# Graph attention stack on eight cores: the leaky slope in ScalarE's eviction, attention columns kept with the features, edge terms transposed

## The edit

The leaky slope is made in the eviction of the logits (`Prelu` with the slope as alpha), and VectorE's maximum is gone; the negative row maximum comes from one reduction. The two attention columns stay with the 256 feature columns in one tensor of 258, split together. For the four-head layer the attention weights `Wa` are laid out in 128 columns, in four groups of 32 with the heads in the first four columns of each, the rest zero, and both halves of 64 columns are equal; the edge terms are computed transposed (columns of `Wa` in the partitions), and partitions 64 to 127 are replaced by their low parts, so that one product with a 0/1 operand sums high and low. The tiles are placed anew and all engines' lists are written anew; the twelve small transfers for each stack of queries and keys are as before.

```diff
-         ("W3", C * 2 * D), ("Wa", C * 2 * H2), ("adjT", P)]
+         ("W3", C * 2 * D), ("Wa", C * P), ("adjT", P)]
...
+                wide = [P, G, D + 2]
+                g.xT, g.wh, g.kk = both_at(i, 2, "xT", halves), both_at(i, 4, "wh", wide), both_at(i, 6, "kk", halves)
+                g.eT = at(i, 8, "eT", [P, G * P], F32R)
-                g.e0, g.e2, g.e3 = ((hi[:, i], lo[:, i]) for hi, lo in (e0, e2, e3))
+                g.e0, g.e3 = (tuple(t[:, :, D:] for t in pair) for pair in (g.wh, g.wh3))
...
-                    high(n + "_hi", g.nth(f"{n}_{b}"), pair[0][:, b], g.bank(b, slice(0, D)), n + "_ps")
+                    high(n + "_hi", g.nth(f"{n}_{b}"), pair[0][:, b], g.bank(b, slice(0, D + 2)), n + "_ps")
...
-                high(n + "_m", g.nth(n + "a" + b), m, z, n.replace("g", "z") + "_ps", scale=slope)
+                high(n + "_m", g.nth(n + "a" + b), m, z, n.replace("g", "z") + "_ps", ACT.Prelu, alpha=slope)
...
+            def er(g):
+                high("er_hi", g.all, g.eT[:], g.bank(1, slice(0, G * P)), "er_ps")
...
+                V.tensor_tensor(pick_src[:], ident[:, 0:H2], ident[:, P // 2:P // 2 + H2], ALU.add)
+                V.tensor_tensor(pick_dst[:], ident[:, P // 4:P // 4 + H2], ident[:, 3 * P // 4:3 * P // 4 + H2], ALU.add)
...
+                V.tensor_copy(src_cols[:], f(pick_src[:]).unsqueeze(2).to_broadcast([P, H2, P])).then_inc(S["cols_ready"], 1)
...
-            def edge_columns(g, n, k, e, pair, b):
-                dve.wait_ge(S[n + "_hi"], g.nth(f"{n}_{b}"))
-                V.tensor_copy(e[0][:, b], g.bank(b, slice(D, D + 2))).then_inc(S["ec" + k], 1)
-                dve.wait_ge(S["ec" + k], g.nth(f"{n}_{b}"))
-                V.tensor_tensor(e[1][:, b], g.bank(b, slice(D, D + 2)), f(e[0][:, b]), ALU.subtract).then_inc(S["ed" + k], 1)
-                low(n + "_lo", g.nth(f"{n}_{b}"), pair[1][:, b], g.bank(b, slice(0, D)), pair[0][:, b], n + "_hi")
...
-            def leaky(g, n, z, m, small, b=""):
+            def top_of(g, n, m, small, b=""):
                 dve.wait_ge(S[n + "_m"], g.nth(n + "b" + b))
-                V.tensor_tensor(m, m, z, ALU.max).then_inc(S[n + "_l"], 1)
-                dve.wait_ge(S[n + "_l"], g.nth(n + "b" + b, 2, 1))
-                V.tensor_reduce(small(0), m, AX, ALU.max).then_inc(S[n + "_l"], 1)
-                dve.wait_ge(S[n + "_l"], g.nth(n + "b" + b, 2, 2))
-                V.tensor_scalar(small(1), small(0), -1.0, None, ALU.mult).then_inc(S[n + "_top"], 1)
+                V.tensor_reduce(small(1), m, AX, ALU.max, negate=True).then_inc(S[n + "_top"], 1)
...
             def er(g):
-                dve.wait_ge(S["er_ps"], g.all)
-                e = g.bank(1, slice(0, G * 2 * H2)).rearrange("p (g e) -> p g e", g=G)
-                V.tensor_copy(g.e2[0], e).then_inc(S["ec2"], 1)
-                dve.wait_ge(S["ec2"], g.all)
-                V.tensor_tensor(g.e2[1], e, f(g.e2[0]), ALU.subtract).then_inc(S["ed2"], 1)
+                low_half = g.eT[P // 2:P]
+                low("er_lo", g.all, low_half, g.bank(1, slice(0, G * P))[P // 2:P], low_half, "er_hi")
...
-                for b in range(G):
-                    last = natural(g, 1, b * 2 * H2, 2 * H2, g.bT, b, WA)
-                last.then_inc(S["er_ps"], 1)
+                transposed(g, 1, 0, WA, g.bT).then_inc(S["er_ps"], 1)
...
             def g2a(b):
                 def fn(g):
-                    pe.wait_ge(S["ed2"], g.all)
-                    edges(g, b, part(g.e2, ALL, b, slice(0, H2)), part(g.e2, ALL, b, slice(H2, 2 * H2)), mask2_r[:]).then_inc(S["z2_ps"], 1)
+                    pe.wait_ge(S["er_lo"], g.all)
+                    if g.first:
+                        pe.wait_ge(S["cols_ready"], 1)
+                    T_.matmul(g.bank(b), ident_b[:], mask2_r[:].rearrange("p h n -> p (h n)"), start=True, stop=False)
+                    T_.matmul(g.bank(b), g.eT[:, node(b)], src_cols[:].rearrange("p h n -> p (h n)"), start=False, stop=False)
+                    for h in range(H2):
+                        last = T_.matmul(g.bank(b, slice(h * P, (h + 1) * P)), pick_dst[:, h:h + 1].to_broadcast([P, P]),
+                                         g.eT[:, node(b)], start=False, stop=h == H2 - 1)
+                    last.then_inc(S["z2_ps"], 1)
                 return fn
```

More of the change, by code:

```diff
@@ L56 @@
     "POOL": """
[L57 to L60, removed]
+        x0.0 Wq.0 x0.1 Wk.0 Wv.0 Wo.0 x0.2 n0.0 xr.0 Wh.0 n0.1 x0.3 Wout.0 n0.2 xr.1 xr.2 w1.0 w2.0 n0.3 W3.0 xr.3 n1.0 x2.0
@@ L61 @@
+        n1.1 x2.1 xb.0 xb.1 g2c0.0 g2c1.0 g2c0.1 g2c1.1 n1.2 n1.3 hh0.0 hh1.0 x2.2 hh2.0 hh3.0 xb.2 g2c0.2 g2c1.2 hh0.1 g2c0.3
+        hh1.1 g2c1.3 x2.3 xb.3 hh2.1 hh3.1 hh0.2 hh1.2 hh2.2 hh3.2 hh0.3 hh1.3 o3T.0 f1h.0 hh2.3 hh3.3 o3T.1 n2.0 f1h.1 n3.0
+        o3T.2 x3T.0 n2.1 f1h.2 n3.1 x3T.1 o3T.3 n2.2 f1h.3 n3.2 x3T.2 n2.3 n3.3 x3T.3 n4.0 n4.1 n4.2 n4.3""",
     "ACT": """
-        Wq.0 x0.0 x0.1 Wk.0 wh_0.0 wh_1.0 Wv.0 wh_0.1 wh_1.1 g0b.0 Wo.0 g0b.1 g0c.0 pt0.0 x0.2 g0c.1 Wh.0 pt0.1 wh_0.2 wh_1.2
@@ L63 @@
[L63 to L70, removed]
@@ L71 @@
-        g3b.3 av3.2 g3c.3 pt3.3 o3T.2 x3T.0 av3.3 f1.2 f1h.2 mm0.0 o3T.3 f1.3 x3T.1 f1h.3 mm1.0 mm0.1 x3T.2 mm1.1 mm0.2 mm1.2
-        x3T.3 mm0.3 mm1.3""",
-    "DVE": """
[L74 to L86, removed]
@@ L87 @@
-    "PE": """
[L88 to L96, removed]
+        Wq.0 x0.0 x0.1 wh_0.0 wh_1.0 Wk.0 wh_0.1 Wv.0 g0b.0 wh_1.1 g0c.0 Wo.0 pt0.0 x0.2 g0b.1 Wh.0 g0c.1 wh_0.2 pt0.1 wh_1.2
@@ new lines @@
+        x1T.0 q.0 g0b.2 k.0 x0.3 v.0 g0c.2 x1T.1 Wout.0 wh_0.3 wh_1.3 pt0.2 w1.0 q.1 g0b.3 g0c.3 v.1 pt0.3 w2.0 W3.0 k.1 e0.0
+        x1T.2 p0.0 q.2 e1.0 k.2 x1T.3 p1.0 e0.1 p0.1 e2.0 e1.1 v.2 p2.0 q.3 e2.1 p1.1 e3.0 e0.2 k.3 p3.0 e1.2 v.3 p0.2 e3.1
+        p2.1 oT.0 p1.2 p3.1 e0.3 x2.0 x2T.0 oT.1 p0.3 e2.2 er.0 e1.3 p2.2 e3.2 g2b0.0 g2b1.0 p1.3 x2.1 x2T.1 p3.2 g2c0.0 er.1
+        g2c1.0 e2.3 g2b0.1 g2d0.0 p2.3 oT.2 e3.3 g2d1.0 g2c0.1 p3.3 g2b1.1 gx0.0 g2c1.1 oT.3 gx1.0 g2d0.1 g2d1.1 hT0.0 x2T.2
@@ new lines @@
+        hT1.0 hh0.0 gx0.1 hT2.0 hh1.0 er.2 x2.2 x2T.3 gx1.1 hh2.0 hT3.0 er.3 g2b0.2 hh3.0 g2b1.2 hT0.1 g2c0.2 g2c1.2 g2b0.3
+        hh0.1 g2d0.2 hT1.1 g2c0.3 g2d1.2 wh3_0.0 g2b1.3 hT2.1 hh1.1 wh3_1.0 gx0.2 g2c1.3 gx1.2 hT3.1 x2.3 g2d0.3 g2d1.3 hT0.2
+        g3b.0 hh2.1 hT1.2 hh3.1 g3c.0 hh0.2 gx0.3 hT2.2 hh1.2 hT3.2 pt3.0 wh3_0.1 wh3_1.1 hh2.2 gx1.3 hh3.2 av3.0 g3b.1 hT0.3
+        g3c.1 hh0.3 hT1.3 wh3_0.2 o3T.0 hh1.3 pt3.1 hT2.3 hT3.3 f1.0 av3.1 f1h.0 hh2.3 wh3_1.2 hh3.3 o3T.1 g3b.2 g3c.2 pt3.2
@@ new lines @@
+        f1.1 f1h.1 av3.2 wh3_0.3 wh3_1.3 o3T.2 x3T.0 g3b.3 f1.2 g3c.3 f1h.2 mm0.0 pt3.3 mm1.0 av3.3 x3T.1 o3T.3 mm0.1 f1.3
+        f1h.3 mm1.1 x3T.2 mm0.2 mm1.2 x3T.3 mm0.3 mm1.3""",
+    "DVE": """
+        masks.0 W0.0 wh_0.0 wh_1.0 g0b.0 wh_0.1 wh_1.1 g0c.0 pt0.0 g0b.1 av0.0 n0.0 g0c.1 n0b.0 pt0.1 wh_0.2 wh_1.2 x1T.0 av0.1
+        n0.1 q.0 Pa0.0 g0b.2 k.0 n0b.1 Pa1.0 g0c.2 Pa2.0 x1T.1 v.0 wh_0.3 wh_1.3 pt0.2 q.1 g0b.3 av0.2 Pa3.0 g0c.3 n0.2 Po0.0
+        pt0.3 v.1 k.1 n0b.2 s0.0 s1.0 av0.3 x1T.2 e0.0 n0.3 Po1.0 p0.0 q.2 k.2 o0.0 n0b.3 e1.0 s0.1 s2.0 x1T.3 p1.0 Po2.0 e0.1
+        p0.1 s1.1 Po3.0 o1.0 e2.0 e1.1 o0.1 s2.1 q.3 p2.0 v.2 e2.1 s3.0 p1.1 o2.0 s0.2 s1.2 o1.1 e3.0 k.3 e0.2 s3.1 p3.0 e1.2
+        p0.2 v.3 o3.0 e3.1 p2.1 b3.0 oT.0 p1.2 p3.1 o0.2 wo.0 n1.0 o2.1 s0.3 n1b.0 o3.1 o1.2 s2.2 e0.3 x2T.0 oT.1 s1.3 p0.3
+        s3.2 e2.2 er.0 e1.3 wo.1 n1.1 p2.2 g2b0.0 e3.2 n1b.1 o0.3 p1.3 x2T.1 o2.2 p3.2 g2b1.0 o1.3 er.1 s2.3 g2c0.0 o3.2 g2c1.0
+        e2.3 s3.3 g2b0.1 p2.3 oT.2 g2d0.0 e3.3 g2d1.0 o2.3 g2c0.1 p3.3 g2b1.1 gx0.0 o3.3 wo.2 g2c1.1 n1.2 oT.3 gx1.0 g2d0.1
+        n1b.2 wo.3 g2d1.1 n1.3 x2T.2 hT0.0 hT1.0 gx0.1 n1b.3 hT2.0 er.2 x2T.3 gx1.1 hT3.0 er.3 g2b0.2 g2b1.2 hT0.1 g2c0.2
+        g2c1.2 g2b0.3 g2d0.2 hT1.1 wh3_0.0 g2d1.2 g2c0.3 g2b1.3 hT2.1 gx0.2 g2c1.3 wh3_1.0 gx1.2 g2d0.3 g2d1.3 hT3.1 hT0.2
+        g3b.0 hT1.2 g3c.0 gx0.3 hT2.2 hT3.2 pt3.0 wh3_0.1 wh3_1.1 gx1.3 av3.0 hT0.3 g3b.1 hT1.3 wh3_0.2 o3T.0 g3c.1 pt3.1 hT2.3
+        av3.1 hT3.3 wh3_1.2 o3T.1 g3b.2 f2.0 n2.0 g3c.2 pt3.2 n2b.0 n3.0 wh3_0.3 av3.2 n3b.0 wh3_1.3 f2.1 o3T.2 x3T.0 n2.1
+        g3b.3 n2b.1 g3c.3 n3.1 pt3.3 mm0.0 mm1.0 n3b.1 av3.3 x3T.1 f2.2 o3T.3 n2.2 mm0.1 n2b.2 n3.2 mm1.1 am.0 n3b.2 f2.3 n2.3
+        x3T.2 n2b.3 n3.3 n4.0 n3b.3 mm0.2 mm1.2 x3T.3 am.1 am.2 n4.1 n4.2 mm0.3 mm1.3 n4b.0 am.3 n4.3 n4b.1 n4b.2 n4b.3""",
@@ new lines @@
+    "PE": """
+        wh_0.0 wh_1.0 wh_0.1 g0a.0 wh_1.1 pt0.0 g0a.1 av0.0 wh_0.2 pt0.1 wh_1.2 x1T.0 av0.1 q.0 g0a.2 k.0 v.0 x1T.1 wh_0.3
+        wh_1.3 pt0.2 q.1 g0a.3 av0.2 v.1 pt0.3 k.1 s0.0 av0.3 s1.0 x1T.2 p0.0 q.2 k.2 o0.0 s0.1 s2.0 x1T.3 p1.0 v.2 p0.1 s1.1
+        q.3 o1.0 o0.1 p2.0 s2.1 s3.0 p1.1 k.3 o2.0 s0.2 s1.2 o1.1 p3.0 s3.1 p0.2 v.3 p2.1 p1.2 o3.0 oT.0 p3.1 o0.2 o2.1 wo.0
+        o3.1 s0.3 o1.2 s2.2 x2T.0 oT.1 s1.3 p0.3 s3.2 er.0 wo.1 p2.2 o0.3 g2a0.0 g2a1.0 p1.3 o2.2 x2T.1 p3.2 o1.3 er.1 s2.3
```

(61 more changed lines are left out.)

12 lines of the change are left out of this document (5 added, 7 removed).

## The computation

```python
# L0: one head of graph attention
Wh = x @ W
logits = leaky(Wh @ a_src [:, :, None] + Wh @ a_dst [:, None, :], 0.2)
x = norm(x + softmax(where(adj == 0, -inf, logits)) @ Wh)
# L1: masked attention with 8 heads of 32, biases, output projection
x = norm(x + mha(x, adj))
# L2: four attention heads, then one over their 1024 joined features, then a small MLP
def gat(x, W, a):                       # per head
    Wh = x @ W; f1 = Wh @ a[:O]; f2 = Wh @ a[O:]
    e = f1[:, :, None] + f2[:, None, :]
    e = where(adj > 0, where(e > 0, e, 0.01 * e), -1e9)
    return softmax(e) @ Wh
h = elu(gat heads); o = elu(gat(h, W_out, a_out))
x = norm(x + layernorm(relu(o @ w1 + b1) @ w2 + b2 + o) * gamma + beta)
# L3: degree and neighbour sums of two projections
x = norm(x + deg * (x @ Wi + b) + adj @ (x @ Wj))
```

## Where the time went without the edit

| | |
|---|---|
| median of 3 runs | 278.14 us (274.14 to 280.7) |
| the profiled execution's own time | 272.19 us |
| its span | 270.4 us (cores 263.3 to 270.4) |
| TensorE busy, whole span | 211.2 us, 78% |
| VectorE busy | 202.0 us, 75% |
| ScalarE busy | 150.5 us, 56% |
| GpSimd busy | 103.3 us, 38% |
| 45 to 60 us: TensorE, VectorE, ScalarE busy of 15 | 8.44, 13.61, 3.00 |
| 105 to 120 us, the same | 14.55, 11.78, 11.35 |
| 135 to 150 us, the same | 14.84, 11.75, 13.26 |
| 225 to 240 us, the same | 10.79, 14.36, 6.81 |
| loads of ScalarE's function table | 1, 1.28 us |

### Profiler output for the unedited kernel

How to read it: one execution, slowest core, us unless ns; L and a number is a source line. 1 busy time by engine, 2 the same in 40 slices (tenths; PEclk the granted TensorE clock), 3 DMA queues, 4 the chain that set the end, 5 groups by cost and what they waited for, 6 DMA issues and landing times. The chain is left out here.

```text
span 270.4 us, 4549 instructions; the slowest of 8 cores (263.3 to 270.4 us)
## 1 busy us (share of the span) xinstructions
PE 211.2 (78%) x1536; PEld 196.8 (73%) x1536; DVE 202.0 (75%) x587; ACT 150.5 (56%) x442; POOL 103.3 (38%) x109
## 2 busy tenths in 40 slices
...
DMA packets 9255, 16.55 MB, mean 61 GB/s; under 512 B 2064, under 2 KB 4368, under 8 KB 8720
## 3 DMA queue, kind: packets, MB, share of 16 engines
...
## 5 line engine op out<-in xcount | busy, mean ns | idle before, releaser
L399 POOL TENSOR_TENSOR n_ve<-n_mv,eps_t 128x2 f32<-128x2 f32 x20 | 4.3, 217 | 85.1 <-DVE n_mv L797 85.1
L437 POOL TENSOR_TENSOR hT_lo<-he,hT_hi 128x512 fp32r<-128x512 f32 x16 | 20.6, 1290 | 20.7 <-ACT hT_hi L610 20.6
L551 ACT ACTIVATE sm<-ps,s1neg 128x128 f32<-128x128 f32 x64 | 22.6, 372 | 10.0 <-DVE s1neg L862 10.0
L266 PE MATMUL ps<-w_lo,xT_hi 128*128 128x258 f32 x16 | 6.6, 414 | 19.8 <-DVEq L726 19.4
L945 DVE SCALAR_TENSOR_TENSOR he<-he,ps 128x512 f32<-128x512 f32 x16 | 10.9, 683 | 11.2 <-ACT he L484 11.1
L266 PEld LDWEIGHTS ps<-w_lo,xT_hi 128*128 128x128 f32 x16 | 4.5, 283 | 20.0 <-issue 19.4
L266 PE MATMUL ps<-val_lo,pT_hi 128*128 128x128 f32 x64 | 17.7, 277 | 1.0 <-DVE pT_lo L765 0.9
L266 PE MATMUL ps<-w_lo,hT_hi 128*128 128x258 f32 x64 | 18.4, 287 | 0.2 <-POOL hT_lo L437 0.2
L484 ACT ACTIVATE wh_hi<-ps 128x256 fp32r<-128x256 f32 (+1 forms) x20 | 8.5, 424 | 17.6 <-PE ps L268 12.6
L266 PE MATMUL ps<-hT_lo,w_hi 128*128 128x256 f32 x64 | 18.3, 285 | 0.0
L268 PE MATMUL ps<-hT_hi,w_hi 128*128 128x256 f32 x64 | 18.1, 283 | 0.0
...
## 6 DMA issues: line engine op xcount, KB each, us to landing
...
```

The costliest lines, as they stand in the source:

```text
L266: nc.tensor.matmul(dst, a[0], b[1], start=start, stop=False)
L399: nc.gpsimd.tensor_tensor(ve, var, eps_t[:], ALU.add).then_inc(S[n + "_rs"], 1)
L437: nc.gpsimd.tensor_tensor(g.hT[1][:, h], g.he[:, h % 2].rearrange("p (c n) -> p c n", c=C), f(g.hT[0][:, h]), ALU.subtract).then_inc(S["h_ ...
L551: last = nc.scalar.activation(g.sm[:, r], g.bank(u % 2, slice(r * P, (r + 1) * P)), ACT.Exp, bias=g.s1neg[:, u % 2, r:r + 1], scale=SCALE, ...
```

## A guess before measuring

TensorE was taken to bound the middle, VectorE the end. TensorE's 17 us plus VectorE's 4 in the opening and 2 in the tail made 23; counting on 16, 278.1 - 16 = 262 us, range 253 to 272.

## Timing with the edit

Faster: a run takes 6.1% less time than it did.

The changed kernel takes 257.69 us (median of 4 runs, 255.64 to 270.72) against 276.14 us for the kernel before, run beside it (4 runs, 273.38 to 280.7). The ratio is 0.9388 (95% interval 0.9279 to 0.9497): 6% faster, 18.4 us between the medians. The ratios here compare undisturbed executions alone, so they can differ a little from the quotient of two medians.

The account below looks back on a forecast made before the run.

Parts of the forecast that it names:

- the limits and the direction: Whole kernel: TensorE bounds 105 to 225 us, VectorE the end; both lose work; faster by over 2% at 0.84.
- the rival: ScalarE's leaky function outside the shared table: 16 calls, two loads each, 41 us, kernel about 290 us; slower at 0.06.
- TensorE's cut in the middle: Middle: target products 9.0 us, low source product 3.0, edge terms 12 us to 7.0; together 17 us off TensorE.
- 7 of its 23 us: Full effect 23 us, but TensorE won't stay gapless as ScalarE and stage chains come near; 16 us counted on.
- VectorE's share outside the middle: Of VectorE's net saving, some 4 us lie in the opening and 2 in the tail; the rest runs beside TensorE.
- the net 14: VectorE, whole kernel: about 17 us of maxima, casts, low parts and negations go, some 3 us come; net 14 us.

## Review

### Why the prediction was right, and where it was not

**The main cause.** The kernel is 6% faster because the work taken off TensorE and VectorE and the new lists come together. Each alone does little: the changed code with the lists of before measured 0.995 of the time before, the code of before with the new lists 0.984, and both together 0.939. Cut each profiled execution at the first scores product of the masked attention and at the last edge stage of pair 3, into an opening, a middle and a tail. The lists shorten the tail from 47.8 to about 41 us and the opening from 58 to 54 us (medians of the cores). They move work into the middle, where TensorE is the limit, and with the code of before the middle grows from 163.2 to 167.8 us. The changed code takes 65 matrix products out of that middle, and VectorE's maxima, which makes the room: with the new lists it brings the middle down to 159.8 us. Both cuts count there: with only the edge terms put back the middle of cores 4 to 7 had a median of 163.5 us against 159.4, with only the leaky slope put back that of all cores was 162.6. Without the new lists the middle kept its 163 us and TensorE just idled: on the slowest core it was busy for 148.68 us of 164.20, where before it was for 154.67 of 164.50.

**Right: the limits and the direction.** The prediction said that TensorE bounds the middle and VectorE the end, that work goes from both, and that the kernel comes to 262 us (253 to 272). It came to 257.69. Putting the edge terms alone back cost 5.5 to 8.5 us (the first between profiled executions, the second by the ratios to the kernel before), putting the leaky slope alone back on VectorE 5 to 7 us.

**Right: the rival didn't come.** The prediction's strongest way to slower was a leaky function outside the table that exponentials and copies share, with table loads that would have put 41 us on ScalarE. The trace shows one load of 1.28 us, as before.

**Wrong in size: the price of TensorE's products.** For TensorE's cut in the middle the prediction priced each product at the mean duration of its group, 0.28 us for a target product, and got 17 us. Products overlap, so what one costs in a full stretch is the step from one start to the next. TensorE's timeline of the kernel before, over one edge stage (start us, duration us; all at a granted clock of 1.00):

```profile
...
132.63 0.25 PE L268 MATMUL ps<-w_hi,bT_hi 128*128 128x8 f32 x1
132.75 0.39 PE L1079 MATMUL ps<-mask_r,ident_b 128*128 128x512 bf16 x1
132.78 0.57 PE L1081 MATMUL ps<-e_hi,ident_r 128*128 128x512 f32 x1
133.19 0.38 PE L1081 MATMUL ps<-e_lo,ident_r 128*128 128x512 f32 x1
133.40 0.22 PE L1085 MATMUL ps<-ident_r,e_hi 128*128 128x128 f32 x1
133.46 0.27 PE L1085 MATMUL ps<-ident_r,e_lo 128*128 128x128 f32 x1
133.57 0.27 PE L1085 MATMUL ps<-ident_r,e_hi 128*128 128x128 f32 x1
...
134.40 0.39 PE L1079 MATMUL ps<-mask_r,ident_b 128*128 128x512 bf16 x1
...
```

And of the changed kernel:

```profile
...
117.73 0.39 PE L1200 MATMUL ps<-mask_r,ident_b 128*128 128x512 bf16 x1
117.77 0.58 PE L1201 MATMUL ps<-src_cols,eT 128*128 128x512 f32 x1
118.19 0.56 PE L1203 MATMUL ps<-eT,pick_dst 128*128 128x128 f32 x4
118.59 0.39 PE L1200 MATMUL ps<-mask_r,ident_b 128*128 128x512 bf16 x1
...
```

A target product lasts 0.27 us but the next one starts 0.11 us later; it had been counted at two and a half times its price. A stage went from 1.65 to 0.86 us between starts, 8 x 0.79 = 6.3 us in all. The term products step by 0.11 us at 8 columns and by 0.12 at 256, so 12 of them became 6 for about 0.6 us a pair, 2.3 us. Together an estimate of 8.6 us, half of the 17; with the edge terms put back the kernel took 5.5 to 8.5 us more, so the estimate lies at the upper end of what was measured. The Trainium skill, "Perfetto Trace Analysis", section "Identifying the Most-Contended Engine", warns that matmul busy time is no good measure of how near a kernel is to the roofline, as products are pipelined; here the groups of TensorE add up to far more than its 211.2 us, and that agrees. The Trainium skill, "TensorE: Matmul & The Clock Gate", section "Back-to-back issue gap", gives some 81 ns for a product of 128 columns in a stream of weight loads and products. These fp32r products step by 110 ns at a granted clock of 1.00, and the measured step decides.

**Missing: the lists.** The prediction had no term for the new order. It took the order as given and asked how much work goes, and would have said the same of the changed code with the old lists; that kernel measured 272.59 us. It had written off 7 of its 23 us because TensorE would not stay gapless. In the changed kernel TensorE's idle time in the middle did not grow (9.5 us on the slowest core, 9.8 before); with the lists of before it did, to 15.5. That guess, the overpriced products and the missing lists happened to cancel, so the nearness of 262 to 257.69 is in good part luck.

**Wrong in place: VectorE's share outside the middle.** The prediction counted 4 us in the opening and 2 us in the tail for VectorE's lighter work. With the changed code and the lists of before the opening shortened by 1.4 us and the tail not at all (47.8 and 48.0 us); VectorE's busy time in the tail of the slowest core went from 42.91 to 42.25 us. Of the 4 and nearly 8 us that the two stretches lost in the changed kernel, most came with the lists: with the code of before and the new lists they measured 54.2 and 41.6 us.

**Missing: VectorE behind GpSimd.** VectorE's busy time fell by 21.4 us, not by the net 14 that were forecast. The largest part of the surplus, 4.2 us, is eight products in the tail whose work did not change. Their group in the kernel before, and then in the changed one:

```profile
...
L999 DVE SCALAR_TENSOR_TENSOR ob<-ob,n_rs,xb 128x256 f32<-128x256 f32 x8 | 7.7, 1002 | 0.0
...
```

```profile
...
L999 DVE SCALAR_TENSOR_TENSOR ob<-ob,n_rs,xb 128x256 f32<-128x256 f32 x8 | 3.5, 473 | 0.0
...
```

With the changed code and the lists of before they took 1001 ns again, with the code of before and the new lists 475 ns: it is the order. The added length is no work of theirs; it is most likely a wait that the trace counts as busy, as the timelines in the last section suggest.

Another 3.8 us are a single product in the opening of the kernel before: one of the sixteen `scrap<-raw_Wh,att_h` took 4.38 us from 44.00 us on, where the others took 0.42, beside a GpSimd instruction of 4.36 us that had begun at 43.75. Four of the eight cores had one so long, and none of the changed kernel's had, whose longest took 0.62 us. (These sums count the overlap of neighbours, so they needn't add up to the surplus.) The long product does not explain the shorter opening, which in the kernel before was 56.0 to 58.7 us on the cores that had it and 54.1 to 58.5 on the others.
